# The end of a GNN layer block by block: a last sum in halves, bias and ReLU in one VectorE pass, two store queues

## The diff under test

The last two steps (one three tiles deep, one a single tile) are done for block 14 and then for block 15, where only the last step was. The ReLU pass of ScalarE and the addition of VectorE become one VectorE pass, max(y, -b) + (x + b), where GpSimd has made x + b beforehand and -b once. Block 15's sum is copied in two halves of 256 columns by ScalarE, not split, and multiplied by the unrounded float32 W in one matmul instruction for each half, into banks 0 and 1. Its output is finished and stored in halves, one from the sync queue and one from ScalarE's. The loads of x for blocks 14 and 15 are issued ahead of the stores of blocks 12 and 13.

```diff
+            for n in range(FIRST_BLOCK[-1], COL_BLOCKS):
+                load_residual(n)
             for t in range(ALL_STEPS, ALL_STEPS + STORE_AFTER):
                 n = drained_at(t, STORE_AFTER)
                 if n is not None:
                     store(n)
-            for n in range(FIRST_BLOCK[-1], COL_BLOCKS):
-                load_residual(n)
-            for n in range(FIRST_BLOCK[-1], COL_BLOCKS):
+            for n in range(FIRST_BLOCK[-1], COL_BLOCKS - 1):
                 store(n)
+            n = COL_BLOCKS - 1
+            sp.wait_ge(output_ready, n + 1)
+            sp.dma_start(out_blocks[n][:, 0:HALF], x_sb[:, n % X_SLOTS, 0:HALF]).then_inc(stored[n % X_SLOTS], 16)
...
+            for n in range(COL_BLOCKS):
+
+                pool.wait_ge(res_landed[n % X_SLOTS], 16 * (n // X_SLOTS + 1))
+                nc.gpsimd.tensor_scalar(x_sb[:, n % X_SLOTS, :], x_sb[:, n % X_SLOTS, :], bias[:, 0:1], None,
+                                        ALU.add).then_inc(x_biased, 1)
...
-            for c in range(WIDTHS[-1]):
-                act.wait_ge(closing_products, c + 1)
-                sum_to_high(FIRST_BLOCK[-1] + c)
-            for c in range(WIDTHS[-1]):
-                relu(FIRST_BLOCK[-1] + c)
+            n = COL_BLOCKS - 1
+            act.wait_ge(closing_products, 1)
+            sum_to_high(n - 1)
+            act.wait_ge(closing_products, 2)
+            for half in range(2):
+                cols = slice(half * HALF, (half + 1) * HALF)
+                nc.scalar.activation(last_sum[:, cols], banks[:, bank_of(n), cols],
+                                     ACT.Copy).then_inc(last_sum_ready, 1)
+            act.wait_ge(output_ready, n + 2)
+            act.dma_start(out_blocks[n][:, HALF:BANK], x_sb[:, n % X_SLOTS, HALF:BANK]) \
+               .then_inc(stored[n % X_SLOTS], 16)
...
-            def add_x(n):
-                dve.wait_ge(relu_ready, n + 1)
-                dve.wait_ge(res_landed[n % X_SLOTS], 16 * (n // X_SLOTS + 1))
-                nc.vector.tensor_tensor(x_sb[:, n % X_SLOTS, :], x_sb[:, n % X_SLOTS, :],
-                                        relu_out[:, n % OUT_SLOTS, :], ALU.add).then_inc(output_ready, 1)
+            def finish(n):
+                dve.wait_ge(x_biased, n + 1)
+                dve.wait_ge(projected, n + 1)
+                nc.vector.scalar_tensor_tensor(x_sb[:, n % X_SLOTS, :], banks[:, bank_of(n), :], neg_bias[:, 0:1],
+                                               x_sb[:, n % X_SLOTS, :], ALU.max, ALU.add) \
+                  .then_inc(output_ready, 1)
...
-            for c in range(WIDTHS[-1]):
-                sum_to_low(FIRST_BLOCK[-1] + c)
-            for c in range(WIDTHS[-1]):
-                add_x(FIRST_BLOCK[-1] + c)
...
+            n = COL_BLOCKS - 1
+            sum_to_low(n - 1)
+            finish(n - 1)
+            dve.wait_ge(x_biased, n + 1)
+            finish_last(0)
+            finish_last(1)
...
-            t = LAST
-            g = group_of(t)
-            for c in range(WIDTHS[g]):
-                pe.wait_ge(closing_high, c + 1)
-                for k in range(depth_of(t)):
-                    product(t, c, k, h_high, high, t % HIGH_SLOTS)
-                    product(t, c, k, h_low, high, t % HIGH_SLOTS)
-                pe.wait_ge(closing_low, c + 1)
-                for k in range(depth_of(t)):
-                    last = product(t, c, k, h_high, low, t % LOW_SLOTS, stop=k == depth_of(t) - 1)
+            for c in range(WIDTHS[-1]):
+                for t in (LAST - 1, LAST):
+                    pe.wait_ge(closing_high if t == LAST else high_ready, c + 1 if t == LAST else t)
+                    for h in (h_high, h_low):
+                        for k in range(depth_of(t)):
+                            product(t, c, k, h, high, t % HIGH_SLOTS)
+                    pe.wait_ge(closing_low if t == LAST else low_ready, c + 1 if t == LAST else t + 1)
+                    for k in range(depth_of(t)):
+                        last = product(t, c, k, h_high, low, t % LOW_SLOTS, stop=t == LAST and k == depth_of(t) - 1)
                 last.then_inc(closing_products, 1)
-            for c in range(WIDTHS[g]):
-                project(FIRST_BLOCK[g] + c)
+            project(COL_BLOCKS - 2)
+            pe.wait_ge(output_ready, FIRST_BLOCK[-1])
+            for half in range(2):
+
+                pe.wait_ge(last_sum_ready, half + 1)
+                nc.tensor.matmul(banks[:, half, 0:HALF], W_sb[:, :], last_sum[:, half * HALF:(half + 1) * HALF],
+                                 start=True, stop=True).then_inc(last_projected, 1)
```

More of the change, by code:

```diff
@@ L36 @@
 DRAIN_AT = [3, 6, 8, 11, 13, 16]
-PROJECT_AFTER, RELU_AFTER, STORE_AFTER = 1, 4, 9
+PROJECT_AFTER, FINISH_AFTER, STORE_AFTER = 1, 4, 9
 OUT_SLOTS = 2
 EPS = 1e-5
+HALF = BANK // 2
 ALU = mybir.AluOpType
@@ L104, in gnn_layer @@
         sum_low = sb("sum_low", [P, OUT_SLOTS, BANK], F32R)
-        relu_out = sb("relu_out", [P, OUT_SLOTS, BANK])
+        neg_bias = sb("neg_bias", [P, 1])
+        last_sum = sb("last_sum", [P, BANK])
         banks = ctx.enter_context(nc.psum_tensor("banks", [P, PSUM_BANKS, BANK], F32))
@@ L137, in gnn_layer @@
         projected = sem("projected")
-        relu_ready = sem("relu_ready")
+        neg_bias_ready = sem("neg_bias_ready")
+        x_biased = sem("x_biased")
+        last_sum_ready = sem("last_sum_ready")
+        last_projected = sem("last_projected")
         output_ready = sem("output_ready")
@@ L218, in _ @@
                     store(n)
-            for n in range(FIRST_BLOCK[-1], COL_BLOCKS):
-                load_residual(n)
-            for n in range(FIRST_BLOCK[-1], COL_BLOCKS):
+            for n in range(FIRST_BLOCK[-1], COL_BLOCKS - 1):
                 store(n)
+            n = COL_BLOCKS - 1
+            sp.wait_ge(output_ready, n + 1)
+            sp.dma_start(out_blocks[n][:, 0:HALF], x_sb[:, n % X_SLOTS, 0:HALF]).then_inc(stored[n % X_SLOTS], 16)
             for s in range(X_SLOTS):
-                sp.wait_ge(stored[s], 16 * (COL_BLOCKS // X_SLOTS))
+                sp.wait_ge(stored[s], 16 * (COL_BLOCKS // X_SLOTS + (s == n % X_SLOTS)))
         @block.gpsimd
@@ L243, in _ @@
                                             ALU.add, ALU.mult).then_inc(z_ready, 1)
+            pool.wait_ge(params_landed, 32)
+            nc.gpsimd.tensor_scalar(neg_bias[:, :], bias[:, :], -1.0, None, ALU.mult).then_inc(neg_bias_ready, 1)
+            for n in range(COL_BLOCKS):
+                pool.wait_ge(res_landed[n % X_SLOTS], 16 * (n // X_SLOTS + 1))
+                nc.gpsimd.tensor_scalar(x_sb[:, n % X_SLOTS, :], x_sb[:, n % X_SLOTS, :], bias[:, 0:1], None,
+                                        ALU.add).then_inc(x_biased, 1)
         @block.scalar
@@ L277, in sum_to_high @@
                                      ACT.Copy).then_inc(sum_high_ready, 1)
[L279 to L285, removed]
             square(0, range(0, 1))
@@ L330, in _ @@
                     sum_to_high(n)
-                n = drained_at(t, RELU_AFTER)
-                if n is not None:
-                    relu(n)
-            for c in range(WIDTHS[-1]):
-                act.wait_ge(closing_products, c + 1)
-                sum_to_high(FIRST_BLOCK[-1] + c)
-            for c in range(WIDTHS[-1]):
-                relu(FIRST_BLOCK[-1] + c)
+            n = COL_BLOCKS - 1
[9 more added lines that the diff above has]
+               .then_inc(stored[n % X_SLOTS], 16)
         @block.vector
@@ L386, in sum_to_low, with finish_last @@
                                         ALU.subtract).then_inc(sum_low_ready, 1)
-            def add_x(n):
-                dve.wait_ge(relu_ready, n + 1)
-                dve.wait_ge(res_landed[n % X_SLOTS], 16 * (n // X_SLOTS + 1))
-                nc.vector.tensor_tensor(x_sb[:, n % X_SLOTS, :], x_sb[:, n % X_SLOTS, :],
-                                        relu_out[:, n % OUT_SLOTS, :], ALU.add).then_inc(output_ready, 1)
+            def finish(n):
[4 more added lines that the diff above has]
+                  .then_inc(output_ready, 1)
+            def finish_last(half):
+                n = COL_BLOCKS - 1
+                cols = slice(half * HALF, (half + 1) * HALF)
+                dve.wait_ge(last_projected, half + 1)
+                nc.vector.scalar_tensor_tensor(x_sb[:, n % X_SLOTS, cols], banks[:, half, 0:HALF],
+                                               neg_bias[:, 0:1], x_sb[:, n % X_SLOTS, cols],
+                                               ALU.max, ALU.add).then_inc(output_ready, 1)
             mean(0)
@@ L440, in _ @@
                     sum_to_low(n)
-                n = drained_at(t, RELU_AFTER)
+                n = drained_at(t, FINISH_AFTER)
                 if n is not None:
-                    add_x(n)
-            for c in range(WIDTHS[-1]):
-                sum_to_low(FIRST_BLOCK[-1] + c)
-            for c in range(WIDTHS[-1]):
-                add_x(FIRST_BLOCK[-1] + c)
```

(10 more changed lines are left out.)

## What the kernel has to compute

```python
def _layernorm(x, axis=-1, eps=1e-05):
    m = jnp.mean(x, axis=axis, keepdims=True)
    v = jnp.var(x, axis=axis, keepdims=True)
    return (x - m) / jnp.sqrt(v + eps)
...
h = jnp.maximum(_layernorm(x, axis=-1), 0.0)
support = jnp.matmul(h, W)                                # h [8192, 128], W [128, 128]
x = x + jax.nn.relu(jnp.matmul(adj, support) + b)         # adj [8192, 8192], float32
```

## Where the time went without the edit

| what | value |
|---|---|
| time, median of 3 | 731.24 us (731.15 to 732.17) |
| profiled execution: its time, its span | 730.47 us, 728.7 us |
| busy PE, DVE, ACT, POOL | 98%, 85%, 72%, 18% |
| chain of waits that ended last | PE 96% of the span, every other engine 1% or less |
| TensorE busy from 20 to 690 us | 669.6 of 670 us |
| TensorE busy from 715 to 729 us | 8.93 of 14 us |
| transfers: 281.59 MB | 386 GB/s over the span |

### Its profile

How to read it: one execution, slowest core, us unless ns; L and a number is a source line. 1 busy time by engine, 2 the same in 40 slices (tenths; PEclk the granted TensorE clock), 3 DMA queues, 4 the chain that set the end, 5 groups by cost and what they waited for, 6 DMA issues and landing times.

```text
span 728.7 us, 7676 instructions
## 1 busy us (share of the span) xinstructions
PE 713.4 (98%) x3120; PEld 587.3 (81%) x3120; DVE 616.6 (85%) x277; ACT 526.2 (72%) x355; POOL 131.2 (18%) x86
## 2 busy tenths in 40 slices
PE   4999999999999999999999999999999999999997
PEld 2788888888888888888888888888888888888885
DVE  4999998999899888888879888888888888888894
ACT  6888888778888767766667776667666666777772
POOL 3454575554445400000000000000000000000000
PEclk9999999999999999999999999999999999999999
DMA  8999999999999999999999999999999999999982
GB/s 320 425 423 422 424 421 401 400 406 398 398 403 385 382 396 397 414 379 397 366 416 410 394 408 390 382 385 396 378 391 376 392 385 385 398 410 400 390 346 72
DMA packets 32724, 281.59 MB, mean 386 GB/s; under 512 B 3760, under 2 KB 4144, under 8 KB 11056
## 3 DMA queue, kind: packets, MB, share of 16 engines
q1 hardware_dynamic: 32688, 281.10, 96.6%
HBM read 276.89 MB, written 4.19 MB: 386 GB/s over the span
## 4 chain that ended last, share of the span: by engine, by line
PE 96%; DMA 1%; SPq 1%; DVE 1%; ACT 1%; issue 0%
PE banks L454 95%; DMA raw<-adj 1%; PE banks L472 1%; PE banks L474 1%; PE banks L473 1%; DVE low L425 0%; ACT high L314 0%; SPq L163 0%; SPq L182 0%; SPq L191 0%; SPq L190 0%; DVE sum_low L384 0%; ACT relu_out L284 0%; DVE x_sb L391 0%; ACT sum_high L276 0%
## 5 line engine op out<-in xcount | busy, mean ns | idle before, releaser
L425 DVE TENSOR_TENSOR low<-raw,high 128x3072 fp32r<-128x3072 f32 (+1 forms) x170 | 568.8, 3347 | 95.1 <-PE banks L454 83.0
L314 ACT ACTIVATE high<-raw 128x3072 fp32r<-128x3072 f32 (+1 forms) x170 | 470.4, 2767 | 171.9 <-DMA raw<-adj 157.0
L454 PE MATMUL banks<-high,h_high 128*128 128x512 f32 x1024 | 263.6, 391 | 10.2 <-DVE h_low L367 6.0
L454 PE MATMUL banks<-high,h_low 128*128 128x512 f32 x1024 | 262.4, 390 | 0.0
L454 PE MATMUL banks<-low,h_high 128*128 128x512 f32 x1024 | 261.1, 390 | 0.4 <-DVE low L425 0.4
L454 PEld LDWEIGHTS banks<-high,h_high 128*128 128x128 f32 x1024 | 192.9, 188 | 53.0 <-ACT h_high L261 5.9
L454 PEld LDWEIGHTS banks<-low,h_high 128*128 128x128 f32 x1024 | 192.9, 188 | 40.9 <-DVE low L425 0.8
L454 PEld LDWEIGHTS banks<-high,h_low 128*128 128x128 f32 x1024 | 193.1, 189 | 39.9
L240 POOL TENSOR_SCALAR z_sb<-x_sb,neg_mean,rstd 128x128 f32<-128x128 f32 x64 | 109.2, 1718 | 1.8
L232 POOL TENSOR_TENSOR rstd<-var_eps,minus_half 128x4 f32<-128x4 f32 (+2 forms) x17 | 21.7, 1274 | 110.8 <-DVE var_eps L360 110.8
L253 ACT ACTIVATE squares<-x_sb,neg_mean 128x128 f32<-128x128 f32 x64 | 24.9, 390 | 10.4 <-DVE neg_mean L354 10.4
(11 more groups left out here) (17 smaller groups left out, 26.7 us busy)
## 6 DMA issues: line engine op xcount, KB each, us to landing
raw<-adj SPq DMA_DIRECT2D x169, 1536.0 KB, 8.7
x_sb<-x_blocks SPq DMA_DIRECT2D x16, 256.0 KB, 8.2
out_blocks<-x_sb SPq DMA_DIRECT2D x16, 256.0 KB, 8.8
x_sb<-x_rows SPq DMA_DIRECT2D x15, 256.0 KB, 9.1
raw<-adj SPq DMA_DIRECT2D x2, 512.0 KB, 7.0
raw<-adj SPq DMA_DIRECT2D x2, 256.0 KB, 3.9
raw<-adj_end SPq DMA_DIRECT2D x1, 512.0 KB, 7.6
raw<-adj_end SPq DMA_DIRECT2D x2, 256.0 KB, 4.9
```

Source lines behind the costliest of these rows:

```text
L314: nc.scalar.activation(high[:, t % HIGH_SLOTS, 0:columns(t)], raw[:, t % RAW_SLOTS, 0:columns(t)], ACT.Copy).then_inc(high_ready, 1)
L425: nc.vector.tensor_tensor(low[:, t % LOW_SLOTS, 0:columns(t)], raw[:, t % RAW_SLOTS, 0:columns(t)], high[:, t % HIGH_SLOTS, 0:columns(t)]. ...
L454: return nc.tensor.matmul(banks[:, FIRST_BANK[g] + c, :], h[:, (t - FIRST_STEP[g]) * DEPTHS[g] + k, :], tile[:, slot, at:at + BANK], start ...
```

## Forecast, written ahead of the run

The prediction took TensorE, never idle from 20 to 715 us, as the bound, so that only the end counted. Taking 1.5 us off there gave a forecast of 729.7 us, with a range of 729.1 to 730.9.

## Timing with the edit

The edit hardly moved the run time (-0.31%).

The changed kernel took 728.93 us (median of 12 executions, 727.99 to 731.18) against 731.23 us (12, 730.20 to 733.81) for the kernel before on the same chips. The ratio is 0.9969, with a 95% interval of 0.9955 to 0.9982: about 2.3 us faster, with bounds of 1.3 and 3.3 us by the interval.

What follows compares the result with a forecast made beforehand.

Steps and rivals of the forecast that it cites:

- Only the end counts: Body, 20 to 715 us: TensorE never idle, so moving ReLU off ScalarE and x + b onto GpSimd is worth nothing.
- The sum behind the last product: Last product to last VectorE pass: VectorE ends at 724.51, 1.6 us earlier, if TensorE keeps up; 1.5 us taken.
- VectorE's own part: VectorE's last passes at the end: 0.69 us for block 14, then 0.84 us for block 15 in two halves.
- block 14's sum complete 2.7 us earlier: Near the end: block 14's sum completes some 2.7 us earlier, so its split hides under block 15's products.
- The four-pass product: Block 15's product with W at the end: estimated 0.45 to 0.8 us a half; the high end leaves 1.1 us gain.
- The store: From the last addition's end, 726.11, to the span's end, 728.7: 2.6 us, kept unchanged.
- GpSimd last: Rival at the end: GpSimd's x + b of block 15 comes last, near 727; kernel 732.2 us; slower by over 0.2%: 0.06.
- 731.24 minus 1.5, with a range for the end alone: Whole kernel: 1.5 us saved at the end, giving 729.7 us, range 729.1 to 730.9.

## Review

### Why the prediction was nearly right in its mechanism and wrong in its number

**What decided the outcome.** The kernel became faster (728.93 us against 731.23, ratio 0.9969, 0.9955 to 0.9982) because less work stands behind the last product of the main sum: from its end to the end of the span the profiles show 4.79 us against 6.43, so 1.64 us. Block 14's sum is complete and split before that product ends, block 15's needs only a copy in halves and one product for each, and one VectorE pass stands where ReLU and addition did. With the new end alone, the body left as before, the kernel took 729.74 us against 730.81 (ratio 0.9977), and that stretch took 4.91 us. With the body's change alone it took 6.41 us, and the kernel was not faster (ratio 1.0009, 0.9998 to 1.0020).

**The forecast** was 729.7 us, in a range of 729.1 to 730.9, and "faster" as the likelier way. The direction held; the median of 728.93 lies 0.17 us under the range. When the whole change was measured again its median was 729.90, inside the range, so it took the scatter described below to put the first number out of it.

**Only the end counts.** The prediction took the stretch from 20 to 715 us as bound by TensorE and the change there as worth nothing. Right, but for a wait of 0.37 us at 22 us: TensorE is busy without a gap from 25 us to the last product in the profiles before and after, and the body's change alone (x + b on GpSimd, one VectorE pass) gave a ratio of 1.0009 (0.9998 to 1.0020).

**The sum behind the last product.** Right within 0.14 us: 1.5 us was taken, 1.64 measured. From the last product to the last VectorE pass 2.24 us were reckoned, if TensorE keeps up, and 2.34 measured (3.84 before). VectorE's own part came out as reckoned, 1.54 us for its three last passes. The 0.10 us lie ahead of it: it started 0.80 us after the last product, not 0.70, as 0.09 us passed between the end of block 14's products with W and VectorE's start. Both parts of the new end are needed: with only the last step done block by block, not the last two, that stretch took 3.34 us, and with block 15 split and multiplied in three passes 3.37.

One reading was off without harm: the prediction had block 14's sum complete 2.7 us earlier than before. It was complete 2.72 us ahead of the last product, and 0.68 us ahead in the kernel before, so about 2.0 us earlier; the split still ended 1.4 us before the last product did.

**The four-pass product.** The one term without a row was put at 0.45 to 0.8 us a half, and 0.1 us was taken off for it. The profile shows 1.10 us for both halves, starts 0.24 us apart, so about 0.5 us each. It hid under VectorE's work on block 14 (VectorE had no gap from 724.41 on), and the 0.1 us set aside for it was not paid. The Trainium skill ("FP8 and Floating Point Precision", section "TensorE Precision Notes") gives float32 four passes; four passes of 256 columns at this kernel's 0.23 us per 512 are 0.46 us, an estimate that the trace bears out.

**The store.** I kept 2.6 us for it, right within 0.15: 2.45 us on two queues, and 2.50 with block 15 stored whole from one queue. With two queues it lay between 2.24 and 2.52 us in five profiles. The Trainium skill ("Trainium Kernel Development and Optimization", section "Key Constraints") says that several queues save issue time only, as all run on the same 16 DMA engines. The trace agrees, and there was next to no issue time to save: ScalarE's queue began its issue at 725.98, and the sync queue ended its own at 725.58 + 0.42 = 726.00.

**GpSimd last.** The rival way to a slower kernel, in which GpSimd's x + b comes last, did not occur. GpSimd took 3.4 us a block, not up to 7.03, and had both last blocks ready at 718.92, 5.5 us early, as their loads left at 705.62 and not at 717.16.

**The step that failed: 731.24 minus 1.5, with a range for the end alone.** The forecast took the time up to the last product over from before as a fixed amount: the term for its change and its scatter was put at nothing. The range had room for a wrong end (0.6 us below, 1.2 above) and none for the start, which scatters by more.

In eight profiled executions (of the kernels before and after, of five variants and of a repeat) the last product ended at 722.06 to 722.29 us in five and at 723.23, 723.61 and 724.59 in three. In those three TensorE ran six products at half pace (2.76 to 2.93 us against 1.52) just after its wait for the first full matrix tile; in two of them the granted clock was 0.50 to 0.65 there. What brings the slow pace on stays open: the length of the wait alone does not, as it was 0.66 to 1.34 us in the five and 0.95, 1.80 and 3.41 us in the three.

The timed executions scatter alike: of the first 12 of the changed kernel seven lie at 727.99 to 728.95 and five at 729.95 to 731.18, and in 11 more four lie at 728.61 to 729.09 and seven at 729.87 to 730.48, with a median of 729.90 and a ratio of 0.9988 (0.9978 to 0.9998). With the new end alone, whose start and body are those of before, it is the same: five of 11 at 728.50 to 729.14 and six at 729.74 to 730.40. In the first 12 the mean granted clock was 1.000 in all of the seven and 0.997 or 0.998 in four of the five. So a median can jump by a microsecond with the share of good starts.

The kernel before moved too: in the three sessions, each with executions of it beside the others, its medians were 731.23, 730.81 and 730.22, so the 731.24 that the forecast started from was itself a high draw. As an estimate, the median span less the stretch behind the last product leaves 723.0 us before and 722.3 after in the first session, but 722.0 and 723.2 in the repeat: the part ahead of the last product was 0.7 us shorter once and 1.2 us longer once. The means of the two kernels differ by 2.09 and 0.93 us in the two sessions, 1.5 us on average, near the 1.6 of the profiles. So the 0.7 us by which the first comparison beats the end's saving is most likely scatter. That the change leaves the start itself wholly untouched was not shown separately.

### What to carry to other kernels

- When one engine is busy without a gap up to the end, count only from its last instruction to the end of the span, and measure there: that stretch repeated within 0.12 us in four profiles with this end, one of them with a single store for the last block (4.79, 4.83, 4.87, 4.91), where whole times scatter by 2 to 4 us.
- For a gain of that size, put the scatter between executions of the kernel before into the range first, and the doubt of the mechanism second.
- At the end, latency counts and not work: a copy and a four-pass product in halves beat a split with three cheaper passes by 1.0 us up to the last VectorE pass, and only together with a reordering that had the other block ready in time.

### What the runs showed of the hardware

- The four-pass product of one half stands in the profile as two records, 0.24 us apart in their starts for 256 columns each.
- In the profiled repeat of the whole change, six products took 2.93 us at a granted clock of 1.00 in the windows: the pace of the products tells more than that column. The same holds for the first 15 us of every profile, where products that follow each other without a wait start 0.43 us apart and the column reads 1.00; later they start 0.23 us apart.
- GpSimd's x + b over 512 columns took between 1.56 and 4.77 us in the profile of the changed kernel, and what decided it was whether VectorE was in its pass `low` (3.36 us, two inputs from SBUF) when it began. All 11 single passes that began during a `low` ended 1.43 or 1.44 us after that `low` did. The three that began outside one took 1.56 or 1.57 us, although the next `low` began meanwhile; that `low` took 3.36 us twice and 3.70 us once. One case of each, from the timelines of VectorE and GpSimd:

```profile
670.22 1.56 POOL L259 TENSOR_SCALAR x_sb<-x_sb,bias 128x512 f32<-128x512 f32 x1 [11.84 <-DMA x_sb<-x_blocks]
670.42 3.70 DVE L446 TENSOR_TENSOR low<-raw,high 128x3072 fp32r<-128x3072 f32 x1 [1.45 <-PE banks L479]
679.30 3.36 DVE L446 TENSOR_TENSOR low<-raw,high 128x3072 fp32r<-128x3072 f32 x1 [0.66 <-PE banks L479]
679.43 4.66 POOL L259 TENSOR_SCALAR x_sb<-x_sb,bias 128x512 f32<-128x512 f32 x1 [7.64 <-DMA x_sb<-x_blocks]
```

The Trainium skill ("GPSIMD Engine Reference", section "Specifications") has GpSimd's SBUF interface shared with VectorE, in contention with instructions of two SBUF inputs, such as this kernel's `low`. The trace agrees. Over the whole kernel it cost VectorE little: `low` took 3347 ns on average before and 3349 after.
- A store of 256 KB and one of 128 KB both landed 2.0 us after their issue, by the profile's list of issues.
